# Output of a graph-attention and mixture-of-experts layer: indirect transfers of one graph each from GpSimd's queue, or one transfer of a block from SyncE's

### What is the reference?

```python
def layer(x, adj):                       # x, adj: (128, 128, 128) f32
    h = layernorm(x); Wh = h @ W
    e = leaky_relu((Wh @ a1)[:, :, None] + (Wh @ a2)[:, None, :])
    att = softmax(where(adj > 0, e, NEG))
    x = x + gelu(layernorm(att @ Wh) * gamma + beta)
    xn = layernorm(x) * ffn_gamma + ffn_beta
    top_vals, top_idx = top_k(xn @ Wr + br, 2)
    w_full = softmax(top_vals) spread over the 8 experts
    for e in range(8):                   # D = 128, H = 256
        y += (gelu(xn @ W1[e] + b1[e]) @ W2[e] + b2[e]) * w_full[..., e, None]
    return x + y
```

### What was edited?

SyncE issues no output any more. GpSimd makes a table of row numbers with one iota at its start, and its list of stages gets 16 stores, one for each graph, each an indirect transfer of 128 rows of 512 bytes. VectorE signals each graph of the last expert (`graph_done`) where it signalled the block (`added[7]`), and the waits on that signal are rewritten to match.

```diff
     "POOL": """
         ...
-        norm_stats.4 normalise.3 project.2 affine.2 ffn_stats.2 ffn_norm.2 logits.2 normalise.4 project.3 affine.3
-        ffn_stats.3 ffn_norm.3 logits.3 project.4 affine.4 ffn_stats.4 ffn_norm.4 logits.4
+        norm_stats.4 store.0.0 store.0.1 normalise.3 project.2 affine.2 ffn_stats.2 ffn_norm.2 logits.2 store.1.0
+        store.1.1 store.1.2 normalise.4 project.3 affine.3 ffn_stats.3 ffn_norm.3 logits.3 store.2.0 store.2.1
+        store.2.2 store.2.3 project.4 affine.4 ffn_stats.4 ffn_norm.4 logits.4 store.3.0 store.3.1 store.3.2
+        store.3.3 store.4.0 store.4.1 store.4.2
     """,
...
+        row_ids = sb("row_ids", [128, B], U32)
...
-            def store(b):
-
-                sp.wait_ge(added[E - 1], b + 1)
-                q = b % 2
-                sp.dma_start(ov[:, rows(b), :], acc[q][:, 0:BLOCKS[b], :]).then_inc(stored[q], 16)
-
...
-            for b in range(NB):
-                store(b)
             for q in range(2):
-                sp.wait_ge(stored[q], 16 * len(BLOCKS[q::2]))
+                sp.wait_ge(stored[q], 16 * sum(BLOCKS[q::2]))
...
+            out_rows = out.rearrange("b t f -> (b t) f")
+            g.iota(row_ids[:, :], pattern=[[N, B]], base=0, channel_multiplier=1).then_inc(row_ids_ready, 1)
+            pool.wait_ge(row_ids_ready, 1)
...
+                if stage == "store":
+
+                    j = e
+                    pool.wait_ge(graph_done, FIRST_GRAPH[b] + j + 1)
+                    g.indirect_dma_start(
+                        out_rows, bass.IndirectOffsetOnAxis(row_ids[:, FIRST_GRAPH[b] + j:FIRST_GRAPH[b] + j + 1], 0),
+                        acc[b % 2][:, j, :], None).then_inc(stored[b % 2], 16)
...
+                    if e == E - 1:
+                        ins.then_inc(graph_done, 1)
+                if e < E - 1:
+                    ins.then_inc(added[e], 1)
...
                     if b >= 2:
-                        dve.wait_ge(stored[q], 16 * (b // 2))
+                        dve.wait_ge(stored[q], 16 * sum(BLOCKS[q:b:2]))
```

More of the change, by code:

```diff
@@ L246, in gat_moe_kernel, with graphs_before @@
         down = [sem(f"down{e}") for e in range(E)]
-        added = [sem(f"added{e}") for e in range(E)]
+        added = [sem(f"added{e}") for e in range(E - 1)]
         b_term, b_added = sem("b_term"), sem("b_added")
+        graph_done, row_ids_ready = sem("graph_done"), sem("row_ids_ready")
+        def graphs_before(b):
+            return FIRST_GRAPH[b] if b > 0 else 0
         uses = E * HH
@@ L270, in _ @@
             av = adj.rearrange("b t f -> t b f")
-            ov = out.rearrange("b t f -> t b f")
             def rows(b):
@@ L522, in add_expert @@
                                                  gate[q][:, j, e:e + 1], acc[q][:, j, :], ALU.mult, ALU.add)
-                ins.then_inc(added[e], 1)
+                    if e == E - 1:
+                        ins.then_inc(graph_done, 1)
+                if e < E - 1:
+                    ins.then_inc(added[e], 1)
             def normalise(dst, src, mv, rstd, done):
@@ L697, in _ @@
                     dve.wait_ge(g_picked, b + 1)
-                    need(dve, added[E - 1], b - 1)
+                    need(dve, graph_done, graphs_before(b - 1))
                     v.tensor_tensor(gate[q][:, 0:n, :], picked[q][:, 0, 0:n, :], picked[q][:, 1, 0:n, :],
@@ L727, in second_product @@
                 pe.wait_ge(act[e * HH + HH - 1], b + 1)
-                need(pe, added[(e - NYB) % E], b + 1 if e >= NYB else b)
+                if e == (E - 1 + NYB) % E:
+                    need(pe, graph_done, graphs_before(b))
+                else:
+                    need(pe, added[(e - NYB) % E], b + 1 if e >= NYB else b)
                 if b == 0 and e == 0:
```

### What did one profiled run look like?

The page is one execution under the profiler, slowest core; times in us unless marked ns, Lnnn a source line. Parts: engine busy times, 40 slices in busy tenths (PEclk is TensorE's granted clock), DMA queues, the critical chain, the costliest instruction groups (busy, mean ns, idle before and its releaser), DMA issues.

```text
span 154.4 us, 2929 instructions; the slowest of 8 cores (152.1 to 154.4 us)
## 1 busy us (share of the span) xinstructions
PE 136.2 (88%) x939; PEld 127.6 (83%) x939; DVE 108.5 (70%) x453; ACT 80.0 (52%) x158; POOL 44.6 (29%) x77
## 2 busy tenths in 40 slices
PE   0157839699999999999999999999999999999990
PEld 0046728599999999899879889998899999999990
DVE  0464989993998999996998676799384675243262
ACT  3006446237598746794473574839827332636500
POOL 5220954762222772032635303021232010000000
PEclk9999999999999999999999999999999999999999
DMA  3585991000000010000100000001000000110001
GB/s 82 134 251 141 278 279 31 0 0 4 0 4 4 2 34 0 0 4 0 51 2 4 0 0 0 0 4 54 18 0 0 4 0 0 39 33 0 0 0 51
DMA packets 9294, 5.83 MB, mean 38 GB/s; under 512 B 944, under 2 KB 8768, under 8 KB 9280
## 3 DMA queue, kind: packets, MB, share of 16 engines
q1 hardware_dynamic: 8992, 5.46, 12.6%
q10 hardware_dynamic: 288, 0.20, 0.8%
HBM read 4.60 MB, written 1.05 MB: 37 GB/s over the span
## 4 chain that ended last, share of the span: by engine, by line
PE 60%; DVE 16%; issue 8%; DMA 5%; SPq 5%; POOL 3%; ACT 1%; DVEq 0%; POOLq 0%; ACTq 0%
PE y_bank L736 31%; PE hid_bank L765 8%; PE hid_bank L766 8%; PE hid_bank L771 8%; DMA b_rows<-L_ffn_b_dram 5%; DVE acc L521 2%; PE bank_a L849 2%; DVE score L600 2%; SPq L287 1%; DVE x_norm L527 1%; PE bank_a L775 1%; DVE y_norm L527 1%; SPq L286 1%; DVE st_h L507 1%; POOL xn_lo L406 1%
## 5 line engine op out<-in xcount | busy, mean ns | idle before, releaser
L434 ACT ACTIVATE hid<-hid_bank,b_sb 128x384 f32<-128x384 f32 (+2 forms) x80 | 45.8, 604 | 32.8 <-PE hid_bank L771 32.5
L736 PE MATMUL y_bank<-W_sb,hid 128*128 128x128 f32 x512 | 62.1, 276 | 0.2 <-DVE acc L521 0.2
L736 PEld LDWEIGHTS y_bank<-W_sb,hid 128*128 128x128 f32 x512 | 60.2, 192 | 1.0 <-issue 0.5
L521 DVE SCALAR_TENSOR_TENSOR acc<-y_bank,gate,acc 128x128 f32<-128x128 f32 x128 | 36.6, 344 | 20.1 <-PE y_bank L736 19.8
L765 PE MATMUL hid_bank<-xn_hi,W_lo 128*128 128x384 f32 (+2 forms) x80 | 31.0, 388 | 0.0
L766 PE MATMUL hid_bank<-xn_hi,W_hi 128*128 128x384 f32 (+2 forms) x80 | 28.8, 360 | 0.0
L771 PE MATMUL hid_bank<-xn_lo,W_hi 128*128 128x384 f32 (+2 forms) x80 | 27.8, 358 | 0.0
L771 PEld LDWEIGHTS hid_bank<-xn_lo,W_hi 128*128 128x128 f32 x80 | 15.7, 198 | 1.5
L766 PEld LDWEIGHTS hid_bank<-xn_hi,W_hi 128*128 128x128 f32 x80 | 16.0, 200 | 1.0
L765 PEld LDWEIGHTS hid_bank<-xn_hi,W_lo 128*128 128x128 f32 x80 | 15.9, 199 | 1.0
L406 POOL TENSOR_TENSOR xn_lo<-xn,xn_hi 128x384 fp32r<-128x384 f32 (+2 forms) x5 | 5.3, 1053 | 16.9 <-ACT xn L493 16.9
(11 more groups left out here) (106 smaller groups left out, 177.0 us busy)
## 6 DMA issues: line engine op xcount, KB each, us to landing
W_sb<-L_ffn_W_dram SPq DMA_DIRECT2D x1, 1024.0 KB, 11.6
x_in<-x_dram SPq DMA_DIRECT2D x2, 256.0 KB, 7.2
adj_in<-adj_dram SPq DMA_DIRECT2D x2, 256.0 KB, 5.5
out_dram<-acc SPq DMA_DIRECT2D x2, 256.0 KB, 2.3
x_in<-x_dram SPq DMA_DIRECT2D x2, 192.0 KB, 5.9
adj_in<-adj_dram SPq DMA_DIRECT2D x2, 192.0 KB, 6.1
out_dram<-acc SPq DMA_DIRECT2D x2, 192.0 KB, 2.1
x_in<-x_dram SPq DMA_DIRECT2D x1, 128.0 KB, 3.4
```

Source lines behind the costliest of these rows:

```text
L434: a.activation(hid[e % NH][:, h, 0:tokens], hid_bank[m % NHB][:, 0:tokens], ACT.Gelu, bias=b1_sb[:, m:m + 1]).then_inc(act[m], 1)
L521: ins = v.scalar_tensor_tensor(acc[q][:, j, :], y_bank[e % NYB][:, j * D:(j + 1) * D], gate[q][:, j, e:e + 1], acc[q][:, j, :], ALU.mult, ...
L736: ins = t.matmul(y_bank[e % NYB][:, j * D:(j + 1) * D], hid[e % NH][:, h, cols], W2_sb[:, e * HH + h, :], start=(h == 0), stop=(h == HH - 1))
```

### How fast was the old version?

| what | before |
|---|---|
| median of 3 runs | 159.64 us (158.93 to 159.89) |
| span of the profiled execution, slowest core | 154.4 us (cores: 152.1 to 154.4) |
| TensorE busy | 136.2 us, 88% |
| VectorE busy | 108.5 us, 70% |
| ScalarE busy | 80.0 us, 52% |
| GpSimd busy | 44.6 us, 29%, 77 instructions |
| chain that ended last | PE 60%, DVE 16%, issue 8%, DMA 5%, SPq 5%, POOL 3% |
| `out_dram<-acc` transfers | 5 from SyncE's queue, 2.1 to 2.3 us from issue to landing |
| granted TensorE clock of the slowest core | 1.000 of full speed |

### What was predicted before the run?

The prediction took TensorE to bound the kernel (88% busy, almost gapless from 45 us on). Its sum was 159.64 + 2.0 (block 0) + 0.8 (block 2) + 2.1 (end) - 0.2 (smaller transfer) = 164.3 us, range 161.3 to 167.2.

### Faster or slower?

Run time went up by 4.6%.

| what | before | after |
|---|---|---|
| median of 4 runs each | 159.28 us (158.40 to 159.89) | 165.25 us (164.99 to 168.70) |
| ratio | | 1.046, 95% interval 1.037 to 1.055 |
| profiled execution: time and span of its slowest core | span 154.4 us | 164.99 us, span 163.2 us |
| TensorE, VectorE, ScalarE busy | 136.2, 108.5, 80.0 us | 135.8, 106.4, 79.5 us |
| GpSimd busy, instructions | 44.6 us, 77 | 61.0 us, 94 |

A forecast was written before the change was run, and what follows sets the result against it.

The forecast's parts named there:

- The price of a store: GpSimd's indirect stores: no profile row prices one, so each was estimated to take 1.0 us.
- bounds of 0.37 and 1.27 us: For one store on GpSimd: SyncE's issue, 0.37 us, and a GpSimd product, 1.27 us.
- Block 0: Two stores put x_Wa off by about 2.3 us, VectorE's reduction by about 2; TensorE loses about 2.0 us.
- the product named: TensorE's product at 64.28 us, which already waits for VectorE; there TensorE was to lose about 2.0 us.
- Block 1: Three stores take 3 us where GpSimd is free for 2.5 us; nothing or little comes of them.
- Block 2: Four stores delay scale_h by 2.1 us, half perhaps hidden before TensorE needs block 4's normalised rows: 0.8 us.
- The end: After the last graphs, three stores in a row leave at 154.4, where SyncE's left at 152.24: 2.1 us later.
- a smaller transfer: At the end of the kernel, the smaller last transfer may give back 0.2 us.

### Why the prediction held, and which of its terms did not

The forecast was 164.3 us with a range of 161.3 to 167.2, a loss of 4.7 us. The kernel took 165.25 us, and by the ratio of 1.046 the loss was 7.3 us. The direction, and the mechanism that GpSimd issues in front of steps that others wait for and at the end, were right. The sizes were too small: 2.0, 0, 0.8 and 1.9 us for blocks 0, 1, 2 and the end, against 2.2, 0.5, 1.6 and 2.9 measured, and a cost of 1.0 us on some cores was left out. That 165.25 lies only 0.9 us from the forecast is in part luck: the forecast started from 159.64 us, where the ratio puts the kernel before at 158.0.

The main cause: an indirect store occupies GpSimd for 1.23 us (0.96 of work, 0.27 before the next), and the new list put nine of the sixteen in front of steps that VectorE waits for and three behind the last add. With those nine moved to stretches in which GpSimd had been idle, and the last block given back to SyncE, the kernel took 1.002 of before (0.996 to 1.007), with thirteen indirect stores in it. With only the last block given back it was 1.038, with only the nine moved 1.029.

- The price of a store. The forecast took 1.0 us each, from bounds of 0.37 and 1.27 us. The work was 0.96 us, but the pitch, which is what a row of stores costs, was 1.23. Plain transfers of 256 to 512 rows of 512 bytes from GpSimd held it for 0.75 to 0.96 us, no longer for more rows; whether that also holds for an indirect one of more than 128 rows was not tried.
- Block 0. The forecast said that two stores put x_Wa, the products of which VectorE makes the next node scores, off by 2.3 us and that TensorE loses 2.0. x_Wa came 3.0 us late (counted from GpSimd's exponential for block 1's gates it was 4.1 us before, 7.1 after), because the first store also waits for its graph and the two need 2.45 us. The loss was 2.2 us, and not on the spot that the forecast had named: TensorE waited 2.0 us at the transposes of the node scores, which before stood 6.3 us ahead of the product named (57.94 against 64.28 us). No product with the experts' second weights waited behind it. VectorE had got 1.0 us back on the way: its operation on the scores, 1.69 us when it ran beside GpSimd's sum with x, now ran ahead of that sum and took 0.69.
- The clock. The forecast had nothing for it. After those 2.0 us of standing, the granted clock was 0.50 (1.2 GHz) for about 3 us on two of eight cores, which cost them 1.0 us (29.18 against 28.17 us for the same stretch). The slowest core was one of them. With filler products in the wait no core's clock fell in that stretch, but the filler was longer than the wait, so what it could win is open.
- Block 1. The forecast had "nothing or little", the loss was 0.5 us. The three stores put x_Wa off by 3.8 us, not 3.0, and VectorE stood 2.8 us for the next scale_h (the scale of a block's attention output); TensorE's one wait behind them was 0.4 us; against that, two of its small steps for the gates that took 0.97 and 0.72 us beside x_Wa before took 0.17 and 0.16.
- Block 2. The forecast was 0.8 us, the loss 1.6. scale_h came 3.2 us late in place of 2.1 (from the exponential for block 3's gates it was 6.3 us before, 9.5 after), and about half was hidden before TensorE needed the result, as forecast.
- The end. The forecast was 2.1 us less 0.2 for a smaller transfer, the loss 2.9: three stores need 0.96 + 2 x 1.23 us. By the DMA packets in the traces of the slowest cores, the smaller transfer was done 0.9 us after its issue ended, where SyncE's took 1.35, but the span ended 1.28 us after the last packet in place of 0.76, so nothing came back. What the 0.5 us are is open; with a plain transfer of the whole block from GpSimd they are not there (0.85).

The Trainium skill ("DMA: Bandwidth & Descriptors", section Specifications) gives about 1 us to the first byte for software descriptors and 0.6 for hardware ones. Counted from the start of the last issue, the first packet starts after 1.49 us from GpSimd and 0.85 from SyncE, so the traces have 0.6 us of difference and both figures are higher. The difference lies in the issue (0.96 against 0.37 us): from its end it is 0.5 us with both. The forecast's price of a store already held it. "Perfetto Trace Analysis", section "DMA Instruction — SWDGE (GPSIMD)", of the Trainium skill says that the interval shown for such an instruction ends when its descriptors are made; that the first packet starts 0.5 us behind that end agrees with it.

### What carries over to other kernels?

A transfer moved to GpSimd's queue costs an instruction of that engine, here 1.23 us for an indirect one, so cut the output into few and place each where the next step in the list is not yet due; with that, thirteen of them left the time of the slowest core at 1.002 of before, though VectorE stood 2.6 to 4.0 us beside some of them on three of eight cores. The last store should go out in one piece from a queue with a cheap issue, since every microsecond behind the last add is one of the kernel's. When a wait is put into a gapless stream of products, count the slower clock behind it too.

### What did the runs show of the hardware that was not expected?

VectorE operations with both inputs in SBUF are stretched when they run beside a GpSimd tensor operation: 1.69 us for 0.69 (the scores), and 2.38 for 0.16 (a product of 4 columns beside x_Wa). Before, VectorE and GpSimd at 61 us:

```profile
60.81 1.28 POOL L391 TENSOR_TENSOR x<-x_in,h_act 128x512 f32<-128x512 f32 x1 [3.71 <-ACT h_act L481]
60.95 1.69 DVE L600 SCALAR_TENSOR_TENSOR score<-mask 128x512 f32<-128x512 f32 x1
```

The same after, ahead of GpSimd's sum:

```profile
64.22 0.69 DVE L613 SCALAR_TENSOR_TENSOR score<-mask 128x512 f32<-128x512 f32 x1
...
64.83 1.28 POOL L401 TENSOR_TENSOR x<-x_in,h_act 128x512 f32<-128x512 f32 x1 [4.29 <-ACT h_act L491]
```

Beside an indirect store the 4-column product kept its 0.16 us. The Trainium skill ("SBUF — State Buffer", section "Who interferes with whom") says that a VectorE instruction with two SBUF inputs contends with a GpSimd instruction that reads SBUF; the trace agrees. One step with a single tensor as input, the sum for the gates, was stretched beside x_Wa too, 0.97 us for 0.17. By this a delay of GpSimd can give time back, or, as with the five plain stores, cost more than its own length.

In the three kernels with block 2's stores moved behind the last gates (124 to 130 us), one to three cores show VectorE standing for 2.6 to 4.0 us between 126 and 144 us with a release that the profile cannot place. In the kernel with thirteen indirect stores and SyncE's last one, for instance, on the slowest core:

```profile
130.41 2.29 DVE L536 SCALAR_TENSOR_TENSOR acc<-y_bank,gate,acc 128x128 f32<-128x128 f32 x8 [4.01 <-remote]
131.68 2.02 PE L757 MATMUL y_bank<-W_sb,hid 128*128 128x128 f32 x16 [1.59 <-DVE acc L536]
```

The products for that add were done at 127.3 us, and TensorE waited for it in its turn. The last stretch was up to 3.7 us longer on those cores. All seven such stands begin while a row of four indirect stores runs: this one begins at 126.4, and the core's four stores started at 123.88, 125.23, 126.46 and 127.69. The kernel before and the one with five plain stores have none on any core. So a contention of indirect transfers with VectorE is not ruled out beside such rows, though most cores went through the same rows without it; no run tried it by itself. The spread of 47 to 53 us in reaching the first gates was not tried either. Both add to the slowest core's time, and single ratios differ from the stretches by up to 2 us.
